# The causal mask of the numerators moved from TensorE to GpSimd

**Trace summary.** The page is one execution under the profiler, slowest core; times in us unless marked ns, Lnnn a source line. Parts: engine busy times, 40 slices in busy tenths (PEclk is TensorE's granted clock), DMA queues, the critical chain, the costliest instruction groups (busy, mean ns, idle before and its releaser), DMA issues. The chain is left out here.

```text
span 4427.3 us, 57113 instructions
## 1 busy us (share of the span) xinstructions
PE 3675.9 (83%) x21642; PEld 1753.0 (40%) x21642; DVE 2153.8 (49%) x3706; ACT 2391.2 (54%) x3642; POOL 376.9 (9%) x276
## 2 busy tenths in 40 slices
PE   4878888888788878887988788879887567599999
PEld 1223333333333334333433343334333323467776
DVE  4431566355635673566446744574455564322222
ACT  1887853875387637763786377636864114011111
POOL 1000000000001000100010000000000000322222
PEclk8999999999999999999999999999999779699999
DMA  5435323532262216222632253224321021311111
GB/s 120 97 76 91 72 49 75 122 70 51 61 136 60 61 51 133 64 65 50 132 64 63 59 123 69 68 59 106 84 51 40 29 58 31 123 49 50 50 48 41
DMA packets 184795, 321.04 MB, mean 73 GB/s; under 512 B 27822, under 2 KB 61871, under 8 KB 183280
## 3 DMA queue, kind: packets, MB, share of 16 engines
q1 hardware_dynamic: 175952, 291.43, 29.7%
q0 software_dynamic: 8576, 25.96, 1.9%
HBM read 215.73 MB, written 101.98 MB: 72 GB/s over the span
## 5 line engine op out<-in xcount | busy, mean ns | idle before, releaser
L842 ACT ACTIVATE prob<-slot 128x1024 f32<-128x1024 f32 (+2 forms) x1280 | 1189.2, 938 | 1226.0 <-PE slot L742 759.4
L853 ACT ACTIVATE slot<-slot 128x1024 f32<-128x1024 f32 x1024 | 1045.6, 1022 | 80.1 <-PE slot L750 80.1
L738 PE MATMUL slot<-turned 99*128 99x512 bf16 (+6 forms) x3072 | 824.4, 343 | 244.8 <-DVE maxes L1092 65.9
L1092 DVE TENSOR_REDUCE maxes<-slot 128x1 f32<-128x768 f32 (+7 forms) x768 | 707.4, 954 | 348.1 <-PE slot L767 344.8
L750 PE MATMUL slot<-plain 96*128 96x512 bf16 x2048 | 619.3, 394 | 127.9 <-ACT slot L853 71.6
L782 PE MATMUL o_bank<-prob,vs 128*17 128x512 f32 (+3 forms) x6144 | 672.0, 512 | 12.9 <-DVE o_sb L1114 6.1
L738 PEld LDWEIGHTS slot<-turned 96*128 96x128 bf16 (+1 forms) x3072 | 279.9, 100 | 696.2 <-issue 163.8
L764 PE MATMUL slot<-turned 96*128 96x512 bf16 (+3 forms) x1536 | 406.7, 344 | 143.5 <-DVE maxes L1092 70.2
L742 PE MATMUL slot<-mask_sb,idb 128*128 128x128 bf16 x2048 | 401.7, 225 | 0.0
L884 POOL TENSOR_TENSOR tmp<-tmp,table_sb 128x1024 f32<-128x1024 f32 x64 | 159.3, 2490 | 2388.9 <-ACT tmp L825 1373.7
L750 PEld LDWEIGHTS slot<-plain 96*128 96x128 bf16 x2048 | 148.0, 99 | 451.8 <-ACT slot L853 191.0
(11 more groups left out here) (143 smaller groups left out, 3432.1 us busy)
## 6 DMA issues: line engine op xcount, KB each, us to landing
head_parts<-parts SPq DMA_DIRECT2D x288, 256.0 KB
turned<-head_parts SPq DMA_DIRECT2D x448, 128.0 KB, 8.0
plain<-head_parts SPq DMA_DIRECT2D x224, 128.0 KB, 6.8
turned<-head_parts SPq DMA_DIRECT2D x64, 384.0 KB, 5.8
turned<-head_parts SPq DMA_DIRECT2D x64, 256.0 KB, 6.2
plain<-head_parts SPq DMA_DIRECT2D x32, 384.0 KB, 4.6
xs<-in_x SPq DMA_DIRECT2D x10, 1024.0 KB, 16.5
plain<-head_parts SPq DMA_DIRECT2D x32, 256.0 KB, 5.3
```

The costliest lines, as they stand in the source:

```text
L738: last = nc.tensor.matmul(dst, head(turned, g % 2, 1, j, rows_)[:, kb * P:(kb + 1) * P], head(turned, g % 2, 0, j, rows_)[:, lo:lo + w], s ...
L842: nc.scalar.activation(dst.rearrange("p (h n) -> p h n", h=heads)[:, :, 0:w], slot[:].rearrange("p (h n) -> p h n", h=heads)[:, :, 0:w], A ...
L853: nc.scalar.activation(slot[:], slot[:], ACT.Exp, scale=SCALE, accum_out=sums[:, qb, h:h + 1]).then_inc(drained(item), 1)
L1092: nc.vector.reduce_max(maxes[:].rearrange("p (j t) -> p j t", t=TT)[:, j:j + heads, qb], slot[:].rearrange("p (h n) -> p h n", h=heads)[:, ...
```

**Starting point.**

- median of 3 runs: 4430.63 us (4428.39 to 4440.68)
- profiled execution: 4429.14 us, span 4427.3 us
- granted TensorE clock, mean: 0.935
- PE (TensorE matmul) busy: 3675.9 us, 83%, 21642 instructions
- PEld (weight load) busy: 1753.0 us, 40%
- DVE (VectorE) busy: 2153.8 us, 49%
- ACT (ScalarE) busy: 2391.2 us, 54%
- POOL (GpSimd) busy: 376.9 us, 9%, 276 instructions

**Reference program.**

```python
# first attention
attn_num = jnp.exp(jnp.einsum('bhqd,bhkd->bhqk', q_rot, k_rot) / scale)
attn_den = jnp.exp(jnp.einsum('bhqd,bhkd->bhqk', q, k) / scale)
attn_den = jnp.sum(attn_den, axis=-1, keepdims=True)
attn = attn_num / attn_den
causal = jnp.tril(jnp.ones((c, c), jnp.float32))[None, None]
attn = jnp.where(causal == 0, 0.0, attn)
y = jnp.einsum('bhqk,bhkd->bhqd', attn, v)
...
# second attention
scores = jnp.einsum('bhqd,bhkd->bhqk', q, k) / np.sqrt(HEAD_DIM)
causal = jnp.tril(jnp.ones((t, t), dtype=bool))
scores = jnp.where(causal, scores, -jnp.inf)
attn = jax.nn.softmax(scores, axis=-1)
out = jnp.einsum('bhqk,bhkd->bhqd', attn, v)
```

**Patch.** The mask product on TensorE is gone from `num`. After the exponential GpSimd sets the masked part of the diagonal blocks of all four heads to zero with one `affine_select` per diagonal step, 512 in all, and `pv` waits for it. `pv` stands two steps behind `num` in place of one, and `prob` has three buffers. The constant mask loses its half for the numerators; the maxima keep their mask product. The scratch space for GpSimd's own DMA descriptors is set to 8192 bytes.

```diff
@@ -30,6 +30,7 @@
 SCALE = 1.0 / 4.0
 MASKED = -1e30
 SLOTS = 3
+PROBS = 3
 
 
 TILES = B * TT + EXPERTS - 1
@@ -157,10 +158,10 @@
 
             early = per if i == NSTEP - 1 else per // 2
             own += dens[:early]
-        if s >= 1:
-            own.append(("pv", a, s - 1, q))
-        if s >= 2 and closes(s - 2):
-            own.append(("ot", a, (s - 2) // NSTEP, STEPS[(s - 2) % NSTEP][0], q))
+        if s >= 2:
+            own.append(("pv", a, s - 2, q))
+        if s >= 3 and closes(s - 3):
+            own.append(("ot", a, (s - 3) // NSTEP, STEPS[(s - 3) % NSTEP][0], q))
         own += late
         if a == 0:
             own += dens[early:]
@@ -168,7 +169,7 @@
         while beside and beside[0][0] <= s:
             now.append(beside.pop(0)[1])
         items += spread(own, now)
-    items += [("pv", a, NALL - 1, q), ("ot", a, GROUPS - 1, 1, q)]
+    items += [("pv", a, NALL - 2, q), ("pv", a, NALL - 1, q), ("ot", a, GROUPS - 1, 1, q)]
     return items + [x for _, x in beside]
 
 
@@ -240,6 +241,11 @@
     return items + placed(items_of_end(), B - 1), len(first)
 
 
+def diagonal(s):
+    half, kb, lo, w = STEPS[s % NSTEP]
+    return lo == kb * P
+
+
 class Plan:
 
 
@@ -252,6 +258,7 @@
             return {x: n for n, x in enumerate(x for x in items if test(x))}
 
         self.slot = number(lambda x: x[0] in self.USE_SLOT)
+        self.masked = number(lambda x: x[0] == "num" and diagonal(x[2]) and x[3] == SCORE_SLOTS[x[2] % NSTEP] - 1)
         self.bank = number(lambda x: x[0] in ("ot", "mx"))
         self.pv = number(lambda x: x[0] == "pv")
         self.half = number(lambda x: x[0] == "pv" and closes(x[2]))
@@ -333,7 +340,7 @@
         perm_sb = sb("perm_sb", [P, 2, P])
         idf = sb("idf", [P, P])
         idb = sb("idb", [P, P], BF16)
-        mask_sb = sb("mask_sb", [P, 2, P], BF16)
+        mask_sb = sb("mask_sb", [P, P], BF16)
         table_sb = sb("table_sb", [P, 2, T])
 
 
@@ -353,7 +360,7 @@
         plain = sb("plain", [P, 2, 2, GROUP * T], BF16)
         turned = sb("turned", [P, 2, 2, GROUP * T], BF16)
         x_plain = plain[:, 0, 0, :].bitcast(F32).rearrange("p (t d) -> p t d", t=TT)
-        prob = sb("prob", [P, 2, GROUP * HALF])
+        prob = sb("prob", [P, PROBS, GROUP * HALF])
         o_sb = sb("o_sb", [P, 2, HALF])
         sums = sb("sums", [P, TT, HEADS])
         recip = sb("recip", [P, 16])
@@ -388,6 +395,7 @@
         parts_out = [sem(f"parts_out{i}") for i in range(2)]
         stack_in = [sem(f"stack_in{i}") for i in range(2)]
         pv_done = sem("pv_done")
+        masked = sem("masked")
         o_drained = sem("o_drained")
         t_filled = sem("t_filled")
         t_drained = sem("t_drained")
@@ -529,7 +537,7 @@
                             par = g % 2
 
                             prior = plan.last_before(lambda k: k[0] == "pv" and k[2] // NSTEP % 2 == par
-                                                     and k[2] % NSTEP == NSTEP - 2, item)
+                                                     and k[2] % NSTEP == NSTEP - 3, item)
                             if prior:
                                 sp.wait_ge(pv_done, plan.pv[prior] + 1)
 
@@ -718,7 +726,6 @@
                             g, i = divmod(s, NSTEP)
                             half, kb, lo, w = STEPS[i]
                             heads = GROUP // SCORE_SLOTS[i]
-                            diagonal = lo == kb * P
                             rows_ = STACK + PARTS * a
                             if i == 0 and part == 0:
                                 if a == 0:
@@ -737,10 +744,7 @@
                                 dst = slot[:, at:at + w]
                                 last = nc.tensor.matmul(
                                     dst, head(turned, g % 2, 1, j, rows_)[:, kb * P:(kb + 1) * P],
-                                    head(turned, g % 2, 0, j, rows_)[:, lo:lo + w], start=True, stop=not diagonal)
-                                if diagonal:
-                                    last = nc.tensor.matmul(dst[:, 0:P], idb[:], mask_sb[:, 0, :],
-                                                            start=False, stop=True)
+                                    head(turned, g % 2, 0, j, rows_)[:, lo:lo + w], start=True, stop=True)
                             give(item, last)
                         elif kind == "den":
                             g, j, qb = item[2:5]
@@ -765,7 +769,7 @@
                                                      head(turned, g % 2, 1, j + k, STACK)[:, at:end],
                                                      start=True, stop=end < w)
                                 last = nc.tensor.matmul(slot[:, k * HALF + w - P:k * HALF + w], idb[:],
-                                                        mask_sb[:, 1, :], start=False, stop=True)
+                                                        mask_sb[:], start=False, stop=True)
                             give(item, last)
                         elif kind == "pv":
                             a, s = item[1:3]
@@ -774,6 +778,8 @@
 
                             for k in range(SCORE_SLOTS[i]):
                                 wait_drained(pe, ("num", a, s, k, q))
+                            if diagonal(s):
+                                pe.wait_ge(masked, plan.masked[("num", a, s, SCORE_SLOTS[i] - 1, q)] + 1)
                             n = sum(m < plan.pv[item] for m in (plan.pv[k] for k in plan.half))
                             if kb == 0 and n >= 1:
 
@@ -782,7 +788,7 @@
                                 last = nc.tensor.matmul(
                                     o_bank[32 * j:32 * j + HD + 1, lo - half * HALF:HALF],
                                     vs[a][:, kb, GROUP * g + j, :],
-                                    prob[:, plan.pv[item] % 2, j * HALF:j * HALF + w],
+                                    prob[:, plan.pv[item] % PROBS, j * HALF:j * HALF + w],
                                     start=kb == 0, stop=closes(s), tile_position=(0, 32 * j))
                             last.then_inc(pv_done, 1)
                         elif kind == "ot":
@@ -834,11 +840,11 @@
                             heads = GROUP // SCORE_SLOTS[s % NSTEP]
                             w = STEPS[s % NSTEP][3]
                             n = plan.pv[("pv", item[1], s, q)]
-                            if part == 0 and n >= 2:
-
-                                act.wait_ge(pv_done, n - 1)
+                            if part == 0 and n >= PROBS:
+
+                                act.wait_ge(pv_done, n - PROBS + 1)
                             slot = filled(act, item)
-                            dst = prob[:, n % 2, heads * part * HALF:heads * (part + 1) * HALF]
+                            dst = prob[:, n % PROBS, heads * part * HALF:heads * (part + 1) * HALF]
                             nc.scalar.activation(dst.rearrange("p (h n) -> p h n", h=heads)[:, :, 0:w],
                                                  slot[:].rearrange("p (h n) -> p h n", h=heads)[:, :, 0:w],
                                                  ACT.Exp, scale=SCALE).then_inc(drained(item), 1)
@@ -872,6 +878,15 @@
                             pool.wait_ge(residual_landed, 16 * (plan.residual[item] + 1))
                             nc.gpsimd.tensor_tensor(xs[:], xs[:], bout_sb[:].unsqueeze(1).to_broadcast([P, TT, D]),
                                                     ALU.add).then_inc(bias_added, 1)
+                        elif item in plan.masked:
+
+                            a, s = item[1:3]
+                            for k in range(SCORE_SLOTS[s % NSTEP]):
+                                wait_drained(pool, ("num", a, s, k, q))
+                            n = plan.pv[("pv", a, s, q)]
+                            block_ = prob[:, n % PROBS, :].rearrange("p (h n) -> p h n", h=GROUP)[:, :, 0:P]
+                            nc.gpsimd.affine_select(block_, block_, [[0, GROUP], [1, P]], ALU.is_ge, 0.0, base=0,
+                                                    channel_multiplier=-1).then_inc(masked, 1)
                         elif kind == "proj":
 
                             n = plan.unit[item]
...
-    keys_first = np.where(at[:, None] > at[None, :], MASKED, 0.0)
-    mask = np.stack([keys_first, keys_first.T], 1)
+    mask = np.where(at[:, None] < at[None, :], MASKED, 0.0)
...
-    nc = bacc.Bacc("TRN2", target_bir_lowering=False, num_devices=1)
+    nc = bacc.Bacc("TRN2", target_bir_lowering=False, num_devices=1, dynamic_dma_scratch_size=8192)
```

**After the run.** The edit cost 1.1% of the run time.

The kernel after takes 4483.73 us (4471.41 to 4494.43, 4 runs) against 4435.66 us for the kernel before in the same comparison: a ratio of 1.0108, with a 95% interval of 1.0075 to 1.0141. It is slower. The profiled execution of the kernel after is the longest of its four, 4494.43 us.

The account below looks back on a forecast made before the run. TensorE was taken to set the pace mostly, ScalarE and VectorE's maxima close behind; 65 us kept of 123 us for mask products plus about 5 us from the order made about 70 us: 4360 us, range 4315 to 4420.

Parts of the forecast that it names:

- the overlap: GpSimd in the attentions: a selection, even behind a 2.5 us rotation product, ends before its product with values two steps later.
- one mask product at 0.06 us of TensorE's time: TensorE in the attentions: products are pipelined, so each costs 0.06 us, not its row's 225 ns; 2048 cost 123 us.
- half of the 123 us would reach the end: Whole kernel: a bit more than half of TensorE's gain from the removed mask products stays, 65 us.
- the waits for maxima and denominators: TensorE's waits for VectorE's maxima (70.2 and 65.9 us) and ScalarE's denominators (61.6 us) grow when TensorE comes sooner.
- a reason for a larger gain: TensorE: where the granted clock is at half, the removed mask products are worth more than 123 us.
- Estimated at 1.2 us each: GpSimd: a selection takes half of a 2490 ns product, 1.2 us; 620 us in all for 512.
- The strongest way to a slower kernel: Selections exceed twice their estimate or delay VectorE: 0.35 us each, 180 us, near 4490 us; slower by over 0.3%: 0.11.
- 5 us, for shorter waits: Products with values, standing two steps behind, wait less for their exponential: about 5 us more gain.

**Why the prediction was wrong.**

The forecast was a faster kernel, 4360 us in a range of 4315 to 4420; it became slower, 4483.73 us against 4435.66, a ratio of 1.0108. The sum of what was measured, by ratios to the kernel before, on 4434 us:

| part of the change | forecast | measured |
|---|---|---|
| products with values two steps behind, three buffers | -5 us | -24 us (ratio 0.9945 alone, with the new scratch size) |
| mask products gone | -65 us of 123 | 0 us (in the new order 0.9944 without them, 0.9945 with them; in the old order 9 us less without them, 0.9979) |
| 512 selections at work on GpSimd | 0 | +21 us (0.9992 with them) |
| selections behind GpSimd's wait for a load | 0 | +51 us (1.0108 against 0.9992) |

**The main cause of the slower kernel is that selections stood behind a wait of GpSimd for a load, which cost 51 us.** GpSimd works through its items in order. The prediction said that a selection, "even one behind a 2.5 us rotation product, should end in time". It looked at GpSimd's busy time and its rotation product, and not at what GpSimd waits for. Once for each sequence its order has a bias addition that needs the residual's load: in the kernel after, in one of the stalls, it waited 16.72 us for the load and worked 4.49 us. Selections behind it came late, and TensorE, which had waited for GpSimd nowhere in the attentions of the kernel before, waited seven times 5.56 to 10.44 us, 64.0 us in all. So the step that failed is the overlap: that a selection ends in time before its product with values. With GpSimd's bias addition moved about three steps later, and nothing else changed in the kernel after, the waits for selections were 8.8 us and the kernel took 4430.48 us, ratio 0.9992. GpSimd's busy time before the change was 9% of the span; that was read as room. Its rows of waits in the kernel before show 993.7 us in eight waits for that load.

**The largest error in the sum is the worth of the mask products.** The prediction took one mask product at 0.06 us of TensorE's time, 123 us in all, and that holds: with each issued twice, TensorE's busy time in the attentions grew by 84 us, and 68 us less at 1.2 GHz are worth up to 34 more. That half of the 123 us would reach the end did not hold. With products with values two steps behind and no selections, the kernel takes 4408.89 us with the mask products, 4408.97 us without them, and 16 us more when each is issued twice. One part of the missing gain is slack: in the first attention, where ScalarE has the denominators as well, a stretch at full clock took 132 us with the products and 131 without, and TensorE's idle time over all attentions grew from 621.6 to 691.0 us. The prediction named this, from the waits for maxima and denominators, but took it for less than half. The other part is the clock, which the prediction used only as a reason for a larger gain: the mean granted clock fell from 0.939 to 0.923 without the products, 143 us more at 1.2 GHz in place of 2.4, worth up to 71 us. A TensorE with less to do spent more time at half speed. The Trainium skill, "TensorE: Matmul & The Clock Gate", "HAM oscillation — how this bites in real kernels", tells of a matmul kernel in which TensorE's waits for a DMA send it back to half rate and the next work starts cold; the trace of the kernel after agrees, with a granted clock of 0.51 around one of the seven stalls and 0.89 ahead of it.

**The selections were cheaper than estimated and yet not free.** Estimated at 1.2 us each, they took 713 ns, 364.3 us in all. The strongest way to a slower kernel had VectorE held up by them, at 180 us; its side and nearly its time (4490 us) came out, but by luck, as the loss came mainly another way: selections at work cost 21 us, about an eighth of that. With the bias addition later, the kernel with its selections has a ratio of 0.9992; with the same selections on a spare tile, for which TensorE doesn't wait, 0.9999; and with no selections 0.9944. So their 21 us are not TensorE's waits for them. With the selections on the spare tile VectorE's busy time rose by 42 us, from 2152.7 to 2194.8. Some 24 us of it are in three groups of operations with both inputs in SBUF (1501 to 1632 ns in the largest); operations with one large input in SBUF grew too (349 to 427 ns), and those that read PSUM did not (1225 and 1224 ns). The Trainium skill, "SBUF — State Buffer", "Who interferes with whom", says that a VectorE instruction with two SBUF inputs contends with a GpSimd instruction that reads SBUF; the rows of two-input operations agree. TensorE's wait for VectorE's rotation product grew from 59.1 to 69.0 us (67.5 with the real selections), which is 8 to 10 of the 21 us. Rotation products that start later on GpSimd, behind its selections, are not seen to cost anything: no engine waited for one. That the rest of the 21 us runs through VectorE as well is likely but not shown.

**The new order was worth more than said.** The prediction gave products with values two steps behind 5 us, for shorter waits; with the mask products kept and no selections they took 24 us off. The mean clock rose from 0.935 to 0.939, or 2 x 0.065 x 4427.3 = 575 us at 1.2 GHz to 537 us: 38 us less, worth up to 19 us. TensorE's idle time in the attentions is the same before and with the new order, 621.9 and 621.6 us, and its busy time is 22 us less for the same matmuls, so the gain goes with work done at the higher clock and not with less waiting. Why the clock is higher is open. The new scratch size came along with the order; GpSimd issues DMAs of its own only in the experts and the gain lies ahead of them, so the scratch is an unlikely cause, but no run has it alone.

**What to carry to other kernels.**

Before work is moved to an engine that seems idle, read what that engine waits for, item by item in its order, and not its busy share alone: one addition that waits for a load, in an order served item by item, cost 51 us here, and moving it took that away. Do not take the time of a product removed from TensorE as time gained: of 123 us none came out in one order and 9 us in the other, as TensorE's waits and its time at half clock grew. A run with the work left out, and one with it twice, show the worth before any replacement is built.

**What the runs showed that was not expected.**

- With products with values two steps behind, TensorE's load hardly moved the time: with none, 2048 and 4096 mask products the ratios were 0.9944, 0.9945 and 0.9981, and the mean granted clock 0.923, 0.939 and 0.947.
- With the mask left out in the old order the clock fell from 0.935 to 0.919, and the ratio was 0.9979 where 123 us would be 0.972.
- GpSimd's selections are stretched as well as VectorE's operations: 713 ns in the mean against 0.63 to 0.64 us for the many that run alone. In the kernel after, two of them and an operation of VectorE that overlaps them took 2.55 us and 1.53 us:

```profile
2165.93 2.55 POOL L888 TENSOR_SCALAR_AFFINE_SELECT prob<-prob 128x512 f32<-128x512 f32 x2 [0.67 <-ACT prob L848]
```

```profile
2166.45 1.53 DVE L1001 TENSOR_TENSOR rest<-tmp,parts 128x1024 f32<-128x1024 f32 x1
```
